# Windowed attention behind a group norm on 8 cores: another order of loads, statistics and first projections at the beginning

**Trace summary.** How to read it: one execution, slowest core, us unless ns; L and a number is a source line. 1 busy time by engine, 2 the same in 40 slices (tenths; PEclk the granted TensorE clock), 3 DMA queues, 4 the chain that set the end, 5 groups by cost and what they waited for, 6 DMA issues and landing times.

```text
span 855.9 us, 43193 instructions; the slowest of 8 cores (847.3 to 855.9 us)
## 1 busy us (share of the span) xinstructions
PE 727.2 (85%) x16600; PEld 598.2 (70%) x16600; DVE 709.2 (83%) x3304; ACT 699.7 (82%) x2658; POOL 636.5 (74%) x1706
## 2 busy tenths in 40 slices
PE   0000079999999899999999999999999999999996
PEld 0000067888878788888888788788888888888875
DVE  5677968888888788888888888788888888888884
ACT  0000018899899799999999999999999999999995
POOL 6150015766778688888988888888888888888883
PEclk9999999999999999999999999999999999999999
DMA  8999955224323232333233323332333233223101
GB/s 257 321 330 333 322 155 165 57 60 116 105 51 108 86 101 56 102 101 100 56 102 103 101 57 101 92 101 52 105 102 90 65 105 102 53 53 92 30 17 51
DMA packets 44588, 97.45 MB, mean 114 GB/s; under 512 B 10208, under 2 KB 29152, under 8 KB 41312
## 3 DMA queue, kind: packets, MB, share of 16 engines
q1 hardware_dynamic: 42528, 94.54, 37.6%
q10 hardware_dynamic: 1856, 0.15, 0.2%
HBM read 52.18 MB, written 8.39 MB: 71 GB/s over the span
## 4 chain that ended last, share of the span: by engine, by line
PE 80%; issue 9%; DMA 3%; ACT 2%; ACTq 2%; POOL 2%; DVE 1%; POOLq 0%; DVEq 0%
PE s_bank L399 19%; PE t_bank L419 17%; PE o_bank L447 15%; PE kq_bank L349 12%; PE th_bank L419 6%; PE v_bank L374 6%; PE y_bank L459 5%; ACTq L501 2%; DMA bias_raw<-pce_d 2%; ACT probs L543 1%; POOL bias_all L610 1%; DMA bias_raw<-bias_raw 1%; ACT pt_sb L551 1%; DVE probs L752 0%; DVE o_parts L772 0%
## 5 line engine op out<-in xcount | busy, mean ns | idle before, releaser
L649 POOL TENSOR_SCALAR probs<-probs,inv_sum 128x144 f32<-128x144 f32 x1024 | 374.7, 385 | 95.1 <-DVE inv_sum L761 95.1
L543 ACT ACTIVATE probs<-probs,minus_max 128x144 f32<-128x144 f32 x1024 | 410.0, 408 | 0.5 <-DVE minus_max L752 0.4
L752 DVE CUSTOM_DVE_ANT_0 probs<-s_bank,bias_all 128x144 f32<-128x144 f32 x1024 | 253.2, 302 | 69.1 <-PE s_bank L399 66.5
L638 POOL TENSOR_TENSOR q_diag<-q_all,head_mask 128x128 f32<-128x128 f32 x512 | 200.8, 423 | 22.7 <-ACT q_all L532 22.7
L419 PE MATMUL t_bank<-ident,probs 128*128 128x128 f32 x1024 | 209.9, 287 | 5.9 <-DVE pt_sb L768 2.5
L543 ACT ACTIVATION_READ_ACCUMULATOR probs<-probs,minus_max 128x1 f32 x1024 | 199.0, 194 | 0.0
L399 PE MATMUL s_bank<-k_all,q_diag 64*32 64x144 f32 x8192 | 187.2, 289 | 7.1 <-issue 3.1
L768 DVE COPY pt_sb<-t_bank 128x512 f32<-128x512 f32 x256 | 174.9, 683 | 3.2 <-PE t_bank L419 3.2
L419 PEld LDWEIGHTS t_bank<-ident,probs 128*128 128x128 f32 x1024 | 115.8, 141 | 64.4 <-issue 48.7
L551 ACT ACTIVATE pt_sb<-th_bank 64x512 f32<-64x512 f32 x256 | 151.0, 590 | 10.0 <-PE t_bank L419 8.3
L399 PEld LDWEIGHTS s_bank<-k_all,q_diag 64*32 64x32 f32 x8192 | 110.4, 106 | 51.0 <-issue 29.6
(11 more groups left out here) (57 smaller groups left out, 691.3 us busy)
## 6 DMA issues: line engine op xcount, KB each, us to landing
k_all<-x_image_d SPq DMA_DIRECT2D x64, 512.0 KB, 11.4
v_all<-v_stage SPq DMA_DIRECT2D x288, 64.0 KB, 2.1
v_all<-v_all SPq DMA_DIRECT2D x98, 128.0 KB, 2.5
x_band<-x_d SPq DMA_DIRECT2D x9, 1024.0 KB, 5.8
y_strip<-x_own_d SPq DMA_DIRECT2D x8, 1024.0 KB, 6.3
out_d<-y_strip SPq DMA_DIRECT2D x7, 1024.0 KB, 5.1
v_all<-v_all SPq DMA_DIRECT2D x14, 160.0 KB, 2.7
out_d<-y_strip SPq DMA_DIRECT2D x1, 768.0 KB, 3.9
```

The source lines that it names most:

```text
L543: nc.scalar.activation(w, w, ACT.Exp, bias=minus_max[:, J % 2, n:n + 1], scale=-1.0, accum_out=row_sum[:, J % 2, n:n + 1]).then_inc(exp_do ...
L638: ins = nc.gpsimd.tensor_tensor(q_diag[:, J % 2, g, r].rearrange("p i (h q) -> p h i q", h=2), q.unsqueeze(1).to_broadcast([PARTS, 2, 4, QB]),
L649: nc.gpsimd.tensor_scalar(w, w, inv_sum[:, J % 2, n:n + 1], 1.0, ALU.mult, ALU.mult).then_inc(normed, 1)
L752: nc.vector.tensor_tensor_reduce(out=window(J % 2, i, r), in0=s_bank[r][:, WIN_KEYS * (i % 2):WIN_KEYS * (i % 2 + 1)].rearrange("p (c k) - ...
```

**Timings so far.**

| what | us |
|---|---|
| median of 3 runs (lowest to highest) | 855.79 (855.75 to 857.23) |
| the profiled execution's own time | 857.73 |
| its span, slowest core (all cores) | 855.9 (847.3 to 855.9) |
| TensorE busy | 727.2 (85%) |
| VectorE busy | 709.2 (83%) |
| ScalarE busy | 699.7 (82%) |
| GpSimd busy | 636.5 (74%) |
| BATCH_NORM_STATS2, 128 of 684 ns; idle before them for a load | 81.4; 25.9 |
| weight loads of the K and Q projections (L349), mean of one | 0.191 |
| two bands, 1,024 KB each: from issue to landing, over the whole run | 5.8 |

**Computes.**

```python
def _gn(v, G=32, eps=1e-5):                # group norm over 4 channels x 256 x 256
    g = v.reshape(B_, G, C_ // G, H_, W_)
    m = jnp.mean(g, axis=(2, 3, 4), keepdims=True)
    s = jnp.var(g, axis=(2, 3, 4), keepdims=True)
    return ((g - m) / jnp.sqrt(s + eps)).reshape(v.shape)

# x: (2, 128, 256, 256) f32; blocks of 4x4 tokens, 8 heads of 32
proj = xt @ w_in.T + b_in                  # q, k, v of every token
# keys and values of a block: its own and the 8 blocks around it (12x12 = 144 tokens)
scores = jnp.einsum('bhvnqd,bhvnkd->bhvnqk', q, k) * scale + amask
attn = jax.nn.softmax(scores, axis=-1)
out = jnp.einsum('bhvnqk,bhvnkd->bhvnqd', attn, v)
out = out @ w_out.T + b_out
...
x = x + _L0_conv_ref(_gn(x), ...)
```

**Change tried.** The first two bands are loaded ahead of the statistics. Their 12 own rows are counted from `x_band`, so the loads for statistics alone fall from 64 to 61. Of those, every third (20) is summed on ScalarE (one pass for squares, one for the sum, with accumulation), 41 stay on VectorE; the shares of three parts of VectorE's moments and of each of ScalarE's sums are added in one PSUM tile. The last part of the moments is two loads, where it was a quarter of the image. The warm-up transposes of TensorE, 40 in a row, come in portions of 24, 12 and 5. GpSimd forms mean times rstd, and the two memsets of K's edge come behind the variance. The swapped copy of the bias is issued in the midst of ScalarE's sums. K and Q of pieces 0 and 1 are projected ahead of V of piece 0; VectorE biases Q of pieces 0 to 2; `spread_q` does the half that reads the upper band first; a projection waits for the rounded part first and for the split only ahead of the third product.

```diff
-STAT_LOADS = HEIGHT // STAT_ROWS
+BAND_ROWS = BLOCK + STRIP
+STAT_LOADS = (HEIGHT - BAND_ROWS) // STAT_ROWS
 STAT_PIECE = 512
 STAT_PIECES = STAT_ROWS * WIDTH // STAT_PIECE
-STAT_PARTS = (0, 3 * STAT_LOADS // 4, STAT_LOADS)
+BAND_GROUPS = BAND_ROWS * WIDTH // STAT_PIECE
+ALL_GROUPS = HEIGHT * WIDTH // STAT_PIECE
+
+
+SUMMED = tuple(range(1, STAT_LOADS, 3))
+COUNTED = tuple(n for n in range(STAT_LOADS) if n not in SUMMED)
+
+
+STAT_PARTS = (0, 24, len(COUNTED) - 2, len(COUNTED))
+STAT_GROUPS = tuple(n * STAT_PIECES + (BAND_GROUPS if n else 0) for n in STAT_PARTS)
+PARTS_OF_STATS = len(STAT_PARTS) - 1
 PT_OWN, PT_SHARED = 10, 6
-WARM_UP, STAY_WARM = 40, 12
+WARM_UP, STAY_WARM = {6: 24, 2: 12, 0: 5}, 12
...
+        unread = q_all[:].rearrange("p j g b c q -> p (j g b c q)")[:, 0:4 * STAT_ROWS * WIDTH].rearrange("p (s k n) -> p s k n", s=2, k=2)
...
 
             consts = ((w_in, w_in_t), (w_out, w_out_t), (b_in[:], b_in_c), (b_out[:], b_out_c),
                       (ident[:], ident_d), (group_avg[:], group_avg_d), (head_mask[:], head_mask_d), (edge_block[:], edge_d))
+            load_band(0)
+            load_band(1)
             for n in range(STAT_LOADS):
 
-                if n >= STAT_BUFS:
-                    sp.wait_ge(stat_read, n - STAT_BUFS + 1)
+                if n - STAT_BUFS in SUMMED:
+                    sp.wait_ge(stat_summed, SUMMED.index(n - STAT_BUFS) + 1)
+                elif n >= STAT_BUFS:
+                    sp.wait_ge(stat_read, COUNTED.index(n - STAT_BUFS) + 1)
                 sp.dma_start(stat_in[:, n % STAT_BUFS, :], x_image[n]).then_inc(stat_loaded[n % STAT_BUFS], 16)
                 if n == STAT_BUFS - 1:
                     for dst, src in consts:
                         sp.dma_start(dst, src).then_inc(loaded_const, 16)
-            load_band(0)
-            load_band(1)
 
...
 
             pe.wait_ge(tables_ready, 1)
 
-            pe.wait_ge(avg_in, 1)
-            nc.tensor.matmul(o_bank[:, 0:2], group_avg[:, 0], moments[:, 0], start=True, stop=False)
-
-
-            pe.wait_ge(stat_read, STAT_LOADS - 3)
-            for m in range(WARM_UP):
-                nc.tensor.transpose(t_bank[:, 0:PARTS], ident[:], ident[:])
-
-            pe.wait_ge(avg_in, 2)
-            nc.tensor.matmul(o_bank[:, 0:2], group_avg[:, 1], moments[:, 1], start=False, stop=True).then_inc(avg_out, 1)
+            avg = o_bank[:, 0:2]
+
+            def average_sums(k):
+                pe.wait_ge(stat_summed, k + 1)
+                nc.tensor.matmul(avg, group_avg[:], sums[:, k], start=k == 0, stop=False)
+
+            def average_moments(part):
+                pe.wait_ge(avg_in, part + 1)
+                return nc.tensor.matmul(avg, group_part[:, part], moments[:, part], start=False, stop=part == PARTS_OF_STATS - 1)
+
+            def warm_up(left):
+                pe.wait_ge(stat_read, len(COUNTED) - left)
+                for m in range(WARM_UP[left]):
+                    nc.tensor.transpose(t_bank[:, 0:PARTS], ident[:], ident[:])
+
+            for k in range(len(SUMMED) - 2):
+                average_sums(k)
+            average_moments(0)
+            warm_up(6)
+            average_sums(len(SUMMED) - 2)
+            average_moments(1)
+            warm_up(2)
+            average_sums(len(SUMMED) - 1)
+            warm_up(0)
+            average_moments(2).then_inc(avg_out, 1)
             for m in range(STAY_WARM):
...
 
             def project(bank, n, c0):
                 for m, (x_part, w_part) in enumerate(PRODUCTS):
+                    if x_part == 1:
+                        pe.wait_ge(xh_split, at(n + 1))
                     mm = nc.tensor.matmul(bank, w_parts[:, w_part, c0:c0 + PARTS], xh_parts[:, n % 2, x_part],
                                           start=m == 0, stop=m == len(PRODUCTS) - 1)
                 return mm
 
             def project_k(n):
 
-                pe.wait_ge(xh_split, at(n + 1))
+                pe.wait_ge(xh_rounded, at(n + 1))
                 pe.wait_ge(k_ready, at(n))
-                pe.wait_ge(q_biased, at(n))
+                if n > AHEAD:
+                    pe.wait_ge(q_biased, at(n))
                 for g in range(HG):
                     mm = project(kq_bank[:, g * PIECE_TOKENS:(g + 1) * PIECE_TOKENS], n, (HG + g) * PARTS)
...
-            for n in range(AHEAD):
-                if n == EARLY:
-                    scores(0, 0)
+            for n in range(EARLY):
                 project_k(n)
                 project_q(n)
-                if n == 0:
-                    project_bias()
+            project_bias()
+            project_v(0)
+            scores(0, 0)
+            project_v(1)
+            for n in range(EARLY, AHEAD):
+                project_k(n)
+                project_q(n)
                 project_v(n)
...
-            act.wait_ge(bias_in, 16 * N_BIAS)
-            for pair in range(HEADS // 2):
-                to, src = pair * 2 * QB, (pair ^ 1) * 2 * QB
-                act.dma_start(bias_raw[to:to + 2 * QB, 1], bias_raw[src:src + 2 * QB, 0]).then_inc(bias_swapped, 16)
-
-            act.wait_ge(loaded_const, 16 * N_CONST)
             for produced in (k_ready, q_biased, exp_done, pt_act, o_ready):
...
+            def sum_up(k):
+
+                n = SUMMED[k]
+                buf_no = n % STAT_BUFS
+                act.wait_ge(stat_loaded[buf_no], (n // STAT_BUFS + 1) * 16)
+                act.wait_ge(stat_summed, max(k - 1, 0))
+                nc.scalar.activation(unread[:, k % 2, 0], stat_in[:, buf_no, :], ACT.Square, scale=(HEIGHT * WIDTH) ** -0.5,
+                                     accum_out=sums[:, k, 1:2])
+                nc.scalar.activation(unread[:, k % 2, 1], stat_in[:, buf_no, :], ACT.Copy, scale=1.0 / (HEIGHT * WIDTH),
+                                     accum_out=sums[:, k, 0:1]).then_inc(stat_summed, 1)
+
+            for k in range(len(SUMMED)):
+                if k == len(SUMMED) // 2:
+                    act.wait_ge(bias_in, 16 * N_BIAS)
+                    for pair in range(HEADS // 2):
+                        to, src = pair * 2 * QB, (pair ^ 1) * 2 * QB
+                        act.dma_start(bias_raw[to:to + 2 * QB, 1], bias_raw[src:src + 2 * QB, 0]).then_inc(bias_swapped, 16)
+                sum_up(k)
...
-            for n in range(AHEAD):
+            for n in range(EARLY):
                 keep_k(n)
-                bias_q(n)
+            exps(0, 0)
+            for n in range(EARLY, AHEAD):
+                keep_k(n)
             for J in range(STEPS):
                 if J % 2 == 0 and J >= 4:
                     keep_o(J // 2 - 2)
                 for i in range(4):
-                    if J < ALL_QUADS:
+                    if J < ALL_QUADS and (J, i) != (0, 0):
                         exps(J, i)
...
             pool.wait_ge(loaded_const, 16 * N_CONST)
+            for part in range(PARTS_OF_STATS):
+                groups = STAT_GROUPS[part + 1] - STAT_GROUPS[part]
+                then(nc.gpsimd.tensor_scalar(group_part[:, part], group_avg[:], groups / ALL_GROUPS, None, ALU.mult))
...
             nc.gpsimd.tensor_tensor(norm[:, 1:2], var_eps[:], minus_half[:], ALU.pow).then_inc(rstd_ready, 1)
+            pool.wait_ge(rstd_ready, 1)
+            nc.gpsimd.tensor_tensor(norm[:, 2:3], norm[:, 0:1], norm[:, 1:2], ALU.mult).then_inc(mean_ready, 1)
...
-                pool.wait_ge(q_biased, at(piece_seen(G, t * SPAN) + 1))
                 pool.wait_ge(s_made, at(2 * (J - 1)))
-                for g in range(HG):
-                    for r in range(2):
-
+                for r in range(2):
+
+                    pool.wait_ge(q_biased, at(piece_number(G + r, t * SPAN // PIECE) + 1))
+                    for g in range(HG):
                         q = q_all[:, (G + r) % 2, g, 1 - r, 4 * t:4 * (t + 1), :]
...
-            def channel_statistics(part):
-                n0, n1 = STAT_PARTS[part:part + 2]
-                for n in range(n0, n1):
+            band_parts = [x_band[:, 0].rearrange("p k (c b q) -> p (k c) b q", b=BAND_B, q=QB)[:, half * 32:(half + 1) * 32, 1]
+                          for half in range(2)]
+            band_parts += [x_band[:, 1].rearrange("p k n -> p (k n)")[:, k * STAT_PIECE:(k + 1) * STAT_PIECE] for k in range(4)]
+            for b in range(2):
+                dve.wait_ge(x_loaded[b], at(16))
+                for k in ((0, 1), (2, 3, 4, 5))[b]:
+                    nc.vector.bn_stats(stats[:, k, :], band_parts[k])
+
+            for part in range(PARTS_OF_STATS):
+                for m in range(STAT_PARTS[part], STAT_PARTS[part + 1]):
+                    n = COUNTED[m]
                     buf_no = n % STAT_BUFS
                     dve.wait_ge(stat_loaded[buf_no], (n // STAT_BUFS + 1) * 16)
                     for k in range(STAT_PIECES):
-                        ins = nc.vector.bn_stats(stats[:, n * STAT_PIECES + k, :],
+                        ins = nc.vector.bn_stats(stats[:, BAND_GROUPS + m * STAT_PIECES + k, :],
```

(84 more changed lines are left out.)

**Predicted.** It took transfers to bound the statistics and TensorE to carry 80% of the chain behind. Statistics 0, aggregation -0.7, first scores -1.5 and clock -1.0 summed to -3.2 us: 852.6 us, range 849.3 to 857.0.

**After the run.** The edit hardly moved the run time (+0.40%).

| | before | with the change |
|---|---|---|
| median, us | 856.5 | 860.1 |
| ratio to before (95% interval) | | 1.0040 (1.0029 to 1.0052) |
| spans of the profiled execution's cores, mean, us | 850.3 | 853.3 |
| spans, slowest core | 855.9 | 857.6 |

What follows compares the result with a forecast made beforehand.

Steps and rivals of the forecast that it cites:

- the statistics would end at the same time: Statistics loads: 0.5 MB more ahead of the last load (+1.6 us) against less competition from bands; between -2 and +1.6, taken as 0.
- The other half of this step: End of the statistics loads: bands no longer compete with the last loads, a gain set against the +1.6 us of extra bytes.
- the last aggregation would save 0.7 us: Behind the last statistics load: aggregation over 24 elements instead of 192 (1.02 us before), -0.7 us.
- the first scores would come 1.5 us sooner: After the statistics: K and Q of two pieces first and half the spreading early bring first scores 1.5 us sooner.
- less idling would be worth 1 us of clock: TensorE around the first scores: less than the 1.78 us idle before them, so six matmuls after run faster, -1.0 us.
- nearly all of this would be kept: Main loop: nearly all of the summed -3.2 us stays, since TensorE carries 80% of the chain behind it.
- the added waits inside the projections could cost 11 us: Projections: 288 waits for the split, each holding back a weight load by a fifth, add 11 us, giving 864 us; slower 0.14.

Runs made afterwards that it cites:

- the second half of the change alone: Kernel before plus only the new K, Q and V order, Q biases on VectorE, early half spreading and later split wait: 854.8 us, ratio 0.9976.

**Why the prediction was wrong.**

The forecast was 852.6 us, 0.4% faster; the change made the kernel 0.4% slower, 860.1 us against 856.5 (ratio 1.0040, 1.0029 to 1.0052).

**Main cause.** A hole in the transfers from 25 to 35 us. The change gives ScalarE every third statistics load from load 1 on, but ScalarE first issues 16 bias transfers, until 27 us, and begins its first sum at 29 us. SyncE, itself held by eight constants until 24 us, refills the eight buffers in order, so it stood at load 9 for the buffer of load 1, and the DMA engines moved 159 and 152 GB/s in the two halves where they had moved 296 and 317: 1.5 MB less in a stage that is bound by the transfers. The last statistics ended at 119.1 us instead of 115.3. With ScalarE's first sum at load 10 instead of load 1, the rates were 236 and 300 GB/s and the kernel took 857.0 us, ratio 0.9995 (0.998 to 1.0011); this interval does not touch that of the full change, so the hole is worth some 3 us of the time. With the eight constants issued ahead of the bands instead, the hole was gone as well (320 and 318 GB/s); its single time, 857.3 us, lies at the lower end of what the full change took (857.2 to 863.9) and decides nothing alone.

The profiled executions show only a part of these 3 us at the beginning. Of the 3.8 us by which the last statistics ended later, 1.1 came back with the hole mostly closed (118.0 us), 1.8 more with the two bands behind the statistics again (116.3 us), and 0.9 remained. So the hole is shown as the cause of the loss in time, and only in part as the cause of the late statistics.

**Point by point.**

- *That the statistics would end at the same time (between -2 and +1.6 us, taken as 0).* This is the step that failed: they ended 3.8 us later. I summed bytes and compared the work per load with the time per load, and did not ask when the engine that frees a buffer is free itself. The trace of before had the warning: ScalarE's 16 issues ran from 0.73 us for 20 us, and the change puts 2 MB into the queues at 1.2 us (26.5 us then). The other half of this step, that taking the bands away from the last loads would gain time, had the wrong sign: with the hole mostly closed in both, the last statistics ended 1.8 us sooner with the bands behind them than with the bands first. The Trainium skill, "DMA: Bandwidth & Descriptors", section "Issuing engines are not separate DMA queues", says that transfers started by ScalarE and SyncE run on the same 16 DMA engines and interleave; the trace agrees, as ScalarE's issues grew by 6 us with the bands ahead and shrank to 14.0 us with the constants ahead. The section calls the issuing time usually small beside the transfer; here the 16 issues took 26.5 us for 0.07 MB, and the measurement decides.
- *That the last aggregation would save 0.7 us.* It did, 1.02 to 0.26 us, and from the last statistics to the reciprocal deviation it took 2.9 us instead of 3.7. Part of it was paid back on some cores: the warm-up in portions left TensorE idle for over 2 us between them, its granted clock fell to 0.83 in the mean of the cores from 115 to 120 us (0.50 on core 2 from 116 to 120 us, which is its lower level of 1.2 GHz), and the last average came behind five slow transposes. The Trainium skill, "TensorE: Matmul & The Clock Gate", section "What's actually happening", has the throttled state as the default that activity releases; one unbroken batch agreed with it, with a clock of 1.00 throughout. That batch, of 48, with ScalarE's late sums, took 858.9 us all the same (ratio 1.0026, against 0.9995 with the portions); it ended too late and held up the average itself, by 0.8 us, which is a part of the loss.
- *That the first scores would come 1.5 us sooner.* They came 1.4 us sooner behind the deviation (7.2 against 8.5 us), on every core.
- *That less idling would be worth 1 us of clock.* The mechanism held: the clock between 8 and 12 us behind the deviation rose from 0.86 to 1.00, and six matmuls took 0.84 us instead of 1.48 on the core that was read. Only four of the eight cores had the low clock before; they were 1.5 us behind the other four at step 2. Putting V of piece 0 back ahead of K and Q of piece 1 brought the low clock back (0.67, on seven of eight cores) and cost 2.3 us more (859.4 against 857.0 us, both with ScalarE's late sums).
- *That nearly all of this would be kept.* The half with the new order of K, Q and V, alone on the kernel before, gave 854.8 us, ratio 0.9976 (0.996 to 0.9991), so about 2 us of the 2.5 forecast. The number fits better than the reasoning. In the changed kernel the lead of 3.6 us at the first exponential was gone at step 2, and with this half alone step 2 came 22.4 to 23.0 us behind the deviation, where the four cores of before at full clock had reached it at 22.4 and the four at low clock at 23.9. In these traces the earlier scores themselves are not kept; what remains is the clock that no longer falls, and the forecast had added the two. The placement of V, which starts 2 us later than before, made up 29% of the chain of waits there on the core that was read and was not among its larger shares before; whether it is what takes the lead was not settled.
- *That the added waits inside the projections could cost 11 us.* They cost nothing to be seen: 677.5 us from step 4 to step 127 with the second half of the change alone, which has them, and 677.9 without.

**What is left open.** Without the hole the kernel is level with before, not 2 us faster as the second half alone is. The bands ahead of the statistics put half a megabyte more in front of the last load; with the bands behind again and ScalarE's late sums kept, the last statistics ended 1.8 us sooner, but the kernel took 857.7 us (0.9992 to 1.0028 of before), no less. So the bands' place explains the start, and not the time. One candidate was not tested by itself: in both of these kernels, whose warm-up comes in portions, one core of the profiled execution was still at clock 0.50 for the first 4 us behind the deviation, got its first scores at 10.1 and 10.9 us instead of 7.2, and was 3 us or more behind most others at step 16. First scores came as late as this on no core with the unbroken batch (7.2 us) or with the full change (7.1 to 7.2).

**What to carry to other kernels.**

Ahead of handing a share of a stream to another engine, look at when that engine is first free, issuing of transfers included: buffers that are refilled in order make the whole stream wait for the slowest reader, however little it has to do on average. Small transfers that somebody must issue can go ahead of the megabytes, or be kept from an engine that also reads; the first closed the hole here, but moved less in the first 10 us (136 against 203 GB/s). Warming TensorE up without gaps held its clock, but the batch must end before the matmul that matters, which stands behind it in order; that combination was not run. And read more than one core: half of them had none of the low clock that this forecast set out to remove.

**What the runs showed of the hardware that I had not expected.**

- The time to issue a transfer depends on what lies in the queues: one of SyncE's constants took 0.4 to 0.7 us to issue at the very beginning, and up to 4.2 us behind two bands and eight loads; ScalarE's 16 took 14.0, 20.1 or 26.5 us on core 2, by the order of SyncE's transfers alone.
- The low clock outlives its cause: on core 2 TensorE was busy for 4.00 of 4.00 us from 116 to 120 us at a clock of 0.50, after it had worked for 1.27 of the 4 us before.
- Bytes moved and loads landed are different things: with the bands behind the statistics again, the bands' bytes flowed while the last statistics loads were still missing. By the end of the last statistics 36.2 MB had been moved in the mean of the cores, against 34.9 with the bands first. Yet with the bands first (the hole mostly closed in both) the last statistics ended 1.8 us later, not sooner.
